# Adaptive layer norm before a quantized FFN: the inverse deviation and the bias add on GpSimd, rings of four and two

## The edit

The up bias is no longer split into three bf16 parts and added by a matmul with ones; its row is loaded once per batch, repeated over 128 partitions, and GpSimd adds it to x in place. GpSimd also computes `(var + eps) ** -0.5`, which replaces ScalarE's square root and VectorE's reciprocal and Newton step; VectorE keeps six small operations per batch instead of twelve. The x ring has four buffers instead of three, the down weight ring three instead of four, the up weight and bias rings two instead of three. The order of the first loads and some waits ahead of later loads differ. The scratch of the gate weight preparation lies elsewhere, so its waits differ.

```diff
-        xin = [mem3(arena, p * 8192, ST, H) for p in R3]
-        wdn = [mem3(arena, 24576 + p * 2048, HK, KB) for p in R4]
-        wup = [carve(arena, 32768 + p * 2048, H, F32) for p in R3]
-        bup = [arena[0:PARTS, (38912 + p * 1024) // 4:(39936 + p * 1024) // 4].bitcast(BF16) for p in R3]
-        zsb = [carve(arena, 41984 + p * 2048, S, F32) for p in range(2)]
-        col = [carve(arena, 46080 + p * 64, 9, F32) for p in R4]
-        bst = [mem3(arena, 46336 + p * 128, ST, 6) for p in range(2)]
-        mu, mv, ve, sd, rs, n1, n2, rr, shift = [[carve(arena, 46592 + n * 32 + p * 16, ST, F32) for p in range(2)]
-                                          for n in range(9)]
+        xin = [mem3(arena, p * 8192, ST, H) for p in R4]
+        wdn = [mem3(arena, 32768 + p * 2048, HK, KB) for p in R3]
+        wup = [carve(arena, 38912 + p * 2048, H, F32) for p in R2]
+        bup = [carve(arena, 43008 + p * 2048, H, F32) for p in R2]
+        zsb = [carve(hmem, p * 2048, S, F32) for p in R2]
+        col = [carve(arena, 47104 + p * 64, 9, F32) for p in R4]
+        bst = [mem3(arena, 47360 + p * 128, ST, 6) for p in R2]
+        mu, ve, n1, n2, sq, rr, shift = [[carve(arena, 47616 + n * 32 + p * 16, ST, F32) for p in R2]
+                                         for n in range(7)]
+        nhalf = carve(arena, 47872, ST, F32)
...
             def load_y(b):
                 p = profile(b)
-                sp.dma_start(wup[b % 3], wu_dn[bass.ds(p, 1)].rearrange("a p n -> p (a n)")).then_inc(in_y[b % 3], 16)
-                if b == 0:
-                    sp.wait_ge(bias_out, 16)
-                sp.dma_start(bup[b % 3], b_scr[bass.ds(p, 1)].rearrange("a r n -> (a r) n")).then_inc(in_y[b % 3], 16)
+                sp.dma_start(wup[b % 2], wu_dn[bass.ds(p, 1)].rearrange("a p n -> p (a n)")).then_inc(in_y[b % 2], 16)
+
+            def load_bias(b):
+                row = upb[bass.ds(profile(b), 1)].partition_broadcast(P).rearrange("r a n -> r (a n)")
+                sp.dma_start(bup[b % 2], row).then_inc(in_b[b % 2], 16)
 
             def load_x_in(b):
-                sp.dma_start(xin[b % 3], x[b].rearrange("(t p) h -> p t h", p=P)).then_inc(in_x[b % 3], 16)
+                sp.dma_start(xin[b % 4], x[b].rearrange("(t p) h -> p t h", p=P)).then_inc(in_x[b % 4], 16)
 
...
             load_col(0)
             load_xT(1)
             load_wd(1)
-            sp.wait_ge(bias_ok, 1)
-            sp.dma_start(b_scr, bias_part).then_inc(bias_out, 16)
+            load_bias(0)
             load_x_in(0)
             load_y(0)
             load_xT(2)
             load_wd(2)
             load_col(1)
             load_y(1)
+            load_bias(1)
             load_x_in(1)
             load_col(2)
             load_xT(3)
-            load_wd(3)
             load_x_in(2)
-            load_y(2)
             load_blocks(0, 0)
             load_col(3)
+            load_x_in(3)
+            sp.wait_ge(z_done, 1)
+            load_wd(3)
 
 
             for b in range(B):
-                if b + 3 < B:
+                if b + 4 < B:
                     sp.wait_ge(y_done, 4 * b + 4)
-                    load_y(b + 3)
-                if b + 4 < B:
                     if b + 4 == 10:
                         sp.wait_ge(prep_w, NG)
-                    if b + 4 in (11, 12):
-                        sp.wait_ge(part_tr, 4 * (b - 5))
-                    if b + 4 == 13:
-                        sp.wait_ge(prep_lo, NG)
+                    if b + 4 in (11, 12, 13):
+                        sp.wait_ge(prep_lo, b - 6)
+                    if b + 4 == 14:
+                        sp.wait_ge(part_tr, 4 * NG)
                     load_xT(b + 4)
                     load_wd(b + 4)
-                if b + 3 < B:
+                if b + 2 < B:
+                    sp.wait_ge(y_done, 4 * b + 4)
+                    load_y(b + 2)
+                    sp.wait_ge(bias_ok, 4 * b + 4)
+                    load_bias(b + 2)
+                if b + 4 < B:
                     sp.wait_ge(tr_done, 4 * b + 4)
-                    load_x_in(b + 3)
-                if b + 4 < B:
+                    load_x_in(b + 4)
                     sp.wait_ge(h_evac, 4 * b + 4)
                     load_col(b + 4)
...
+            def add_bias(b):
+                r = b % 4
+                pool.wait_ge(in_x[r], 16 * (b // 4) + 16)
+                pool.wait_ge(in_b[b % 2], 16 * (b // 2) + 16)
+                for t in range(ST):
+                    nc.gpsimd.tensor_tensor(xin[r][:, t, :], xin[r][:, t, :], bup[b % 2], ALU.add).then_inc(bias_ok, 1)
+
+            def rstd(b):
+                pool.wait_ge(var_ok, b + 1)
+                wait(pool, yn_ok, b - 1)
+                nc.gpsimd.tensor_tensor(rr[b % 2], ve[b % 2], nhalf, ALU.pow).then_inc(rstd_ok, 1)
+
+            nc.gpsimd.memset(nhalf, -0.5).then_inc(const_ok, 1)
+            add_bias(0)
+            pool.wait_ge(const_ok, 4)
+            for b in range(B):
+                if b + 1 < B:
+                    add_bias(b + 1)
+                if b + 1 in part_at:
+                    part_lower(part_at[b + 1])
+                rstd(b)
+                if b == 2:
+                    all_max(smax_ok, 1, k("smax0"), k("sall0"), sall_ok)
...
-            def std(b):
-                act.wait_ge(var_ok, b + 1)
-                nc.scalar.activation(sd[b % 2], ve[b % 2], ACT.Sqrt).then_inc(std_ok, 1)
-
...
             def stats(b):
 
-                s, r = b % 2, b % 3
-                dve.wait_ge(in_x[r], 16 * (b // 3) + 16)
+                s, r = b % 2, b % 4
                 def add(t):
+                    dve.wait_ge(bias_ok, 4 * b + t + 1)
                     dve.wait_ge(y_done, 4 * b + t + 1)
                     V.tensor_tensor(xin[r][:, t, :], psum[:, py[t % 2], :], xin[r][:, t, :], ALU.add).then_inc(y_added, 1)
 
...
                 bn(3)
 
                 dve.wait_ge(bn_done, 4 * b + 4)
-                V.tensor_tensor(mu[s], bst[s][:, :, 1], bst[s][:, :, 4], ALU.add).then_inc(ag_done, 1)
-                V.tensor_tensor(n1[s], bst[s][:, :, 1], bst[s][:, :, 4], ALU.subtract).then_inc(ag_done, 1)
-                V.tensor_tensor(n2[s], bst[s][:, :, 2], bst[s][:, :, 5], ALU.add).then_inc(ag_done, 1)
-                dve.wait_ge(ag_done, 6 * b + 2)
-                V.scalar_tensor_tensor(rr[s], n1[s], 0.25, n1[s], ALU.mult, ALU.mult).then_inc(ag_done, 1)
-                V.tensor_scalar(mv[s], mu[s], 0.5, None, ALU.mult).then_inc(ag_done, 1)
-                dve.wait_ge(ag_done, 6 * b + 4)
-                V.scalar_tensor_tensor(rs[s], n2[s], 1.0 / H, rr[s], ALU.mult, ALU.add).then_inc(ag_done, 1)
-                dve.wait_ge(ag_done, 6 * b + 6)
-                V.tensor_scalar(ve[s], rs[s], LN_EPS, None, ALU.add).then_inc(var_ok, 1)
-
-            def factors(b):
+                V.scalar_tensor_tensor(n1[s], bst[s][:, :, 1], 1.0, bst[s][:, :, 4], ALU.mult, ALU.subtract).then_inc(ag_done, 1)
+                V.scalar_tensor_tensor(n2[s], bst[s][:, :, 2], H * LN_EPS, bst[s][:, :, 5], ALU.add, ALU.add).then_inc(ag_done, 1)
+                V.scalar_tensor_tensor(mu[s], bst[s][:, :, 1], 1.0, bst[s][:, :, 4], ALU.mult, ALU.add).then_inc(ag_done, 1)
+                dve.wait_ge(ag_done, 4 * b + 1)
+                V.scalar_tensor_tensor(sq[s], n1[s], 0.25, n1[s], ALU.mult, ALU.mult).then_inc(ag_done, 1)
+                dve.wait_ge(ag_done, 4 * b + 4)
+                V.scalar_tensor_tensor(ve[s], n2[s], 1.0 / H, sq[s], ALU.mult, ALU.add).then_inc(var_ok, 1)
+
+            def shifts(b):
 
                 s = b % 2
-                dve.wait_ge(std_ok, b + 1)
-                V.reciprocal(rs[s], sd[s]).then_inc(newton, 1)
-                dve.wait_ge(newton, 4 * b + 1)
-                V.scalar_tensor_tensor(n1[s], rs[s], -0.5, rs[s], ALU.mult, ALU.mult).then_inc(newton, 1)
-                dve.wait_ge(newton, 4 * b + 2)
-                V.tensor_tensor(n2[s], n1[s], ve[s], ALU.mult).then_inc(newton, 1)
-                dve.wait_ge(newton, 4 * b + 3)
-                V.scalar_tensor_tensor(rr[s], n2[s], 1.5, rs[s], ALU.add, ALU.mult).then_inc(newton, 1)
-                dve.wait_ge(newton, 4 * b + 4)
-                V.scalar_tensor_tensor(shift[s], mv[s], -1.0, rr[s], ALU.mult, ALU.mult).then_inc(shift_ok, 1)
+                dve.wait_ge(rstd_ok, b + 1)
+                V.scalar_tensor_tensor(shift[s], mu[s], -0.5, rr[s], ALU.mult, ALU.mult).then_inc(shift_ok, 1)
 
...
             def z_mm(b):
 
                 pe.wait_ge(in_t[b % 4], 16 * (b // 4) + 16)
-                pe.wait_ge(in_z[b % 4], 16 * (b // 4) + 16)
+                pe.wait_ge(in_z[b % 3], 16 * (b // 3) + 16)
                 wait(pe, z_act, b - 1)
                 for kt in range(HK):
-                    last = T.matmul(psum[:, pz[b % 2], :], wdn[b % 4][:, kt, :], hT[b][:, kt, :],
+                    last = T.matmul(psum[:, pz[b % 2], :], wdn[b % 3][:, kt, :], hT[b][:, kt, :],
```

(64 more changed lines are left out.)

## What the kernel has to compute

```python
# conditioning: B = 16 sequences, S = 512 rows, H = 512 columns, bottleneck 128, 8 profiles
z = relu(hidden @ down_w[ids] + down_b[ids])
y = hidden + z @ up_w[ids] + up_b[ids]
mu = mean(y, -1)
var = mean(square(y - mu), -1)
h = (y - mu) * rsqrt(var + 1e-05) * ln_g[ids] + ln_b[ids]
# FFN with 16-bit activations and 4-bit weights in blocks of 32, I = 1536
hq = act_qdq(h)
up = act_qdq(hq @ lpbq_dequant(w_up).T)
gate = act_qdq(hq @ lpbq_dequant(w_gate).T)
gate = act_qdq(gate * fixed_qdq_u16(sigmoid(gate)))
o = act_qdq(gate * up)
out = x + o @ lpbq_dequant(w_down).T
```

## Baseline

| what | value |
|---|---|
| measured time, median of 3 runs | 1757.86 us (1756.65 to 1759.19) |
| profiled execution's own time | 1759.34 us |
| span of the profiled execution | 1757.5 us |
| TensorE busy over the span | 1688.0 us, 96% |
| VectorE / ScalarE / GpSimd busy | 1143.8 / 719.1 / 41.4 us |
| 20 to 40 us: TensorE, VectorE busy; DMA share | 20.00, 14.74 us; 1.03 |
| 40 to 60 us: TensorE, VectorE busy; DMA share; clock | 13.10, 18.52 us; 0.89; 0.91 |
| 60 to 80 us: TensorE, VectorE busy; DMA share; clock | 16.82, 15.60 us; 0.40; 0.76 |
| 160 to 180 us: TensorE, VectorE busy; DMA share; clock | 20.00, 16.48 us; 0.74; 1.00 |
| 200 to 220 us: TensorE, VectorE busy; DMA share; clock | 13.98, 17.22 us; 0.00; 0.91 |

### Profiler output for the unedited kernel

How to read it: one execution, slowest core, us unless ns; L and a number is a source line. 1 busy time by engine, 2 the same in 40 slices (tenths; PEclk the granted TensorE clock), 3 DMA queues, 4 the chain that set the end, 5 groups by cost and what they waited for, 6 DMA issues and landing times.

```text
span 1757.5 us, 19569 instructions
## 1 busy us (share of the span) xinstructions
PE 1688.0 (96%) x7584; PEld 763.9 (43%) x7584; DVE 1143.8 (65%) x1063; ACT 719.1 (41%) x493; POOL 41.4 (2%) x25
## 2 busy tenths in 40 slices
PE   7789889999999999999999999999599999999999
PEld 2344334444444444444444444444244444444444
DVE  4877867966566545598888888888545345445543
ACT  3376612122222222388777787777312112112110
POOL 0020000001011000000000000000000000000000
PEclk9899989999999999999999999999799999999999
DMA  9557314475646222387777777777737546565652
GB/s 340 169 189 234 101 48 171 172 224 169 189 149 205 117 95 116 123 291 247 254 254 259 248 251 255 256 253 268 282 125 293 202 167 265 191 225 204 235 209 105
DMA packets 95350, 358.07 MB, mean 204 GB/s; under 512 B 10003, under 2 KB 18755, under 8 KB 69715
## 3 DMA queue, kind: packets, MB, share of 16 engines
q1 hardware_dynamic: 86818, 340.85, 55.7%
q10 hardware_dynamic: 8496, 16.78, 2.6%
HBM read 214.57 MB, written 143.02 MB: 203 GB/s over the span
## 4 chain that ended last, share of the span: by engine, by line
PE 84%; DVE 7%; DMA 4%; ACT 2%; issue 2%; SPq 0%; POOL 0%; POOLq 0%; ACTq 0%; DVEq 0%
PE psum L1182 19%; PE psum L1183 19%; PE psum L1184 19%; PE psum L1233 7%; PE psum L1235 6%; PE psum L1234 6%; DMA hmem<-up_scr 4%; PE psum L1126 3%; PE psum L1114 3%; PE psum L1125 1%; DVE hmem L1062 1%; DVE arena L1050 1%; PE psum L1134 1%; DVE hmax L804 1%; ACT arena L643 1%
## 5 line engine op out<-in xcount | busy, mean ns | idle before, releaser
L554 ACT ACTIVATE arena<-psum 128x2048 f32<-128x2048 f32 x95 | 178.1, 1875 | 414.6 <-PE psum L1184 414.6
L1182 PE MATMUL psum<-arena,wg_hi 128*128 128x512 f16 x768 | 292.0, 380 | 7.9 <-DVE arena L852 7.9
L1183 PE MATMUL psum<-arena,wg_hi 128*128 128x512 f16 x768 | 291.8, 380 | 0.0
L1184 PE MATMUL psum<-arena,wg_lo 128*128 128x512 f16 x768 | 291.8, 380 | 0.0
L1182 PE MATMUL psum<-arena,hmem 128*128 128x512 f16 x768 | 291.1, 379 | 0.0
L1183 PE MATMUL psum<-arena,hmem 128*128 128x512 f16 x768 | 291.1, 379 | 0.0
L1184 PE MATMUL psum<-arena,hmem 128*128 128x512 f16 x768 | 291.1, 379 | 0.0
L1233 PE MATMUL psum<-hmem 128*128 128x512 f16 x752 | 285.1, 379 | 3.9 <-DVE hmem L1055 3.9
L1234 PE MATMUL psum<-hmem 128*128 128x512 f16 x752 | 285.0, 379 | 0.0
L1235 PE MATMUL psum<-hmem 128*128 128x512 f16 x752 | 285.0, 379 | 0.0
L856 DVE TENSOR_REDUCE gmax<-arena 128x1 f32<-128x2048 f32 (+1 forms) x48 | 109.7, 2286 | 196.4 <-ACT arena L554 196.4
(11 more groups left out here) (150 smaller groups left out, 1784.7 us busy)
## 6 DMA issues: line engine op xcount, KB each, us to landing
gate_scr<-arena SPq DMA_DIRECT2D x48, 1024.0 KB, 3.9
hmem<-gate_scr SPq DMA_DIRECT2D x48, 1024.0 KB, 7.6
up_scr<-arena SPq DMA_DIRECT2D x47, 1024.0 KB, 4.8
hmem<-g_scr SPq DMA_DIRECT2D x48, 512.0 KB, 5.2
hmem<-up_scr SPq DMA_DIRECT2D x24, 1024.0 KB, 6.6
arena<-up_scr SPq DMA_DIRECT2D x24, 1024.0 KB, 8.6
hmem<-xT_in SPq DMA_DIRECT2D x16, 1024.0 KB, 6.4
arena<-x_in SPq DMA_DIRECT2D x16, 1024.0 KB, 5.5
```

Source lines behind the costliest of these rows:

```text
L554: nc.scalar.activation(raw[m % 2], half1[m % 2], ACT.Copy).then_inc(done[m % 2], 1)
L1182: T.matmul(half[m % 2][:, o, :], hi, ah, start=(kt == 0), stop=False)
L1183: T.matmul(half[m % 2][:, o, :], hi, al, start=False, stop=False)
L1184: last = T.matmul(half[m % 2][:, o, :], lo, ah, start=False, stop=(kt == HK - 1))
```

## Expected

Only the conditioning changes, bounded by TensorE from 131 to 202 us and paced by VectorE from 60 to 103 us. Savings of 9, 6 and 1 us less 8 us at the start turn 1757.9 into 1750 us, 8 in 10 between 1742 and 1761.

## On the chip

The edit cost 1.1% of the run time.

The changed kernel takes 1776.62 us (median of 4 runs, 1775.81 to 1778.81) against 1758.53 us for the kernel before on the same chip: a ratio of 1.0106, 95% interval 1.0094 to 1.0118. It is slower by 18 us. The profiled execution has a span of 1774.0 us against 1757.5 us. All of it is lost in the conditioning: the first gate matmul on the chain of waits stands at 247.92 us, before it stood at 229.72 us.

What follows compares the result with a forecast made beforehand.

Steps and rivals of the forecast that it cites:

- savings of 16 us: Conditioning: 9 us from 131 to 202 us, 6 us from 60 to 103 us, about 1 us from ScalarE's stretch and tail.
- a loss of 8 us at the start: Late loads and GpSimd's order move batch 3's first add from 59.85 us to about 68 us.
- The mechanism: At the start, GpSimd adds batch 2's bias before batch 1's power; VectorE gets batch 1's shift only near 49 us.
- the late loads: Shared queue at the start: fourth down weight lands at about 39 us, batch 2's bias row at 43.5 us.
- seven batches save 9 us: From 131 to 202 us TensorE bounds; without the bias matmul a batch takes about 9.4 us instead of 10.67 us.
- the power to run beside one of VectorE's maxima: From batch 2 on, the power, without a row, was taken as shorter than the 2.28 us maximum beside it.
- The rival: Power of about 4 us: VectorE waits some 1.7 us per batch, 1764 us; slower by over 0.2% had chance 0.14.

## Review

### Why the prediction was wrong

The prediction was 1750 us, from savings of 16 us less a loss of 8 us at the start; the kernel took 1776.62 us, against 1758.53 us before, outside the range of 1742 to 1761.

**The main cause.** GpSimd works in order, and the power of a batch stood behind the bias adds of the next batch, which waited for a bias row that came late. With these two swapped and nothing else changed the kernel took 1752.37 us. With the order kept, but rows loaded for the first two batches only and used again for all others, so that none was late, it took 1753.26 us. Either one takes away some 25 us (the ratio to the kernel before is 0.9961 and 0.9965, that of the changed kernel 1.0106), which is the whole loss of 18 us and part of the gain that it hid. The first leaves all loads in place, so the added loads are not what made the kernel slower. In the changed kernel GpSimd waited 74.6 us for rows and VectorE up to 15.1 us at once for a shift; batch 1 was normalized 13.0 us late, batch 8 23.2 us late.

**The mechanism was seen, but only at the start.** The prediction said that GpSimd adds batch 2's bias before it computes batch 1's power, that the row lands at about 43.5 us and that the shift of batch 1 comes near 49 us. The row landed at 45.6 us, the adds took 4.93 us instead of 4.1, the shift came at 51.71 us. The prediction put the loss at the first add of batch 3 at 8 us; it was 13.8 us (73.65 against 59.85 us). The row's 2 us are a slip in units: the loads were counted in pieces of 1024 KB as 1 MB, the throughput in GB/s. Worked out in one unit, the same throughput gives 40.4 us for the fourth down weight and 45.4 us for the row; z of batch 3, which needs that weight, began at 40.76 us. The terms that were too small are the row (2 us later), the adds (0.8 us longer), TensorE at 0.68 of its full clock in 40 to 60 us instead of 0.91, and 1.47 us in which VectorE now waits for GpSimd's maximum of the weight scales. The other part of the start's loss, the late loads, was there as well: without any adds the same point stood at 65.17 us, 5.3 us late, with z of batch 3 starting at 40.94 us, 4.7 us late, where the forecast had its weight land at 39 us.

**The step that failed: seven batches save 9 us.** The prediction costed the steady batches by busy times: TensorE 9.4 us, VectorE below it. It took the power to run beside one of VectorE's maxima, so that nothing waited for it, and carried the adds ahead of the power, which it had seen at the start, no further. In the changed kernel the variance of batch 9 was ready at 173.1 us, the maximum ended at 175.3 us, and the power ended at 178.9 us. By those busy times no engine was too busy, but a loop through several of them was too long. The issue of the bias row of batch 11 waits in SyncE's order for the evacuation of batch 8 (done at 174.0 us); the row is issued at 178.9 and lands at 183.1 us; four adds end at 188.2, the power of batch 10 at 189.2 us; then come the shift, the normalization, the transposes and the evacuation of batch 10, which lets the row of batch 13 be issued. From the normalization of batch 8 to that of batch 10 this took 21.9 us for two batches. From batch 8 to 13 a batch took 10.67 us against 10.68 before, so the 1.3 us and more that the matmul gave back were spent in full; that the two times are so close is chance, since different things set them. With the power first a batch took 8.97 us. Between batches 4 and 8 the same order cost 10 us more, where GpSimd also subtracts the lower parts of the gate weights (4.07 us) ahead of the power: the power of batch 5 ended at 120.9 us. These four batches took 66.7 us, with the power first 57.4 us, before the change 56.6 us.

**The rival named the right place and the wrong reason.** The prediction's strongest case against itself was a power of about 4 us. The power took 1.02 us, and put alone into the kernel before, with the bias left a matmul, it made that kernel faster, 1748.90 us against 1759.44 us. A wait ahead of an operation does what a long operation would do.

**The saving was right in kind, and too small.** The prediction gave 16 us for the matmuls and small operations. Without the adds (the up bias left out of the result, the rows still loaded), and with the loads' loss of 5 us at the start still in it, the kernel took 1740.46 us, 19 us less than before. A steady batch came down by 1.7 us, not 1.27: a pair of passes of the up weight matmul took 1.06 us behind a bias matmul and some 0.92 us without one (3.69 us for the four tiles), on top of the 0.32 us of the bias matmul itself. The power part alone gave 11 us, where about 4 had been expected before that run.

**Stretched small operations: real, and not the cause of the loss.** VectorE's small operations are held while GpSimd adds. Its timeline in the changed kernel, with a row of GpSimd's, shows two of them with adds on GpSimd from 161.36 to 166.28 us, and again where no add runs before 173.00 us:

```profile
162.65 1.23 DVE L778 SCALAR_TENSOR_TENSOR arena<-arena 128x4 f32<-128x4 f32 x1
...
163.99 1.12 DVE L782 SCALAR_TENSOR_TENSOR arena<-arena 128x4 f32<-128x4 f32 x1
...
172.65 0.16 DVE L778 SCALAR_TENSOR_TENSOR arena<-arena 128x4 f32<-128x4 f32 x1
...
172.92 0.16 DVE L782 SCALAR_TENSOR_TENSOR arena<-arena 128x4 f32<-128x4 f32 x1
173.00 2.28 DVE L792 TENSOR_REDUCE hmax<-hmem 128x1 f32<-128x2048 f32 x1
173.00 4.94 POOL L472 TENSOR_TENSOR arena<-arena 128x512 f32<-128x512 f32 x4 [5.71 <-DMA arena<-up_b]
```

In the changed kernel the five ahead of the power sum to 37.6 us; at 0.16 us each they would be 13 us. They count as busy: VectorE was busy 19.66 us from 180 to 200 us. But they are held only while GpSimd adds or subtracts, and the power stands behind that work in GpSimd's order. In single batches it did cost time: in batch 3 the maximum behind the held operations ended at 86.9 us, the power at 85.8 us. With one aggregating instruction per tile in their place, none of them held, VectorE was busy 13.30 us in that stretch, waited for the power instead, and the kernel took 1778.33 us, as long as the changed one. So the wait for the row makes up the loss without any stretch. The kernel without the stretch was ahead for a time, by 5.65 us at batch 8, and had lost that by batch 11; why it was slower from there to batch 11 was not looked into.

**What stays open.** With the power first the kernel is 12 us slower than without the adds. Most of it arises while VectorE quantizes the gate weights and GpSimd adds at the same time. It isn't the waits for rows that are left (10.0 us in all), since the kernel with no row to wait for took 1753.26 us as well. How it divides between adds held by VectorE and VectorE's operations held by adds was not tried. Nor was the stretch tried without the late row: both changes that took away the wait for the row took away most of the stretch as well.

### What to carry to other kernels

An engine that works in order should run what others wait for first and what can wait last: look at every wait that a new operation brings ahead of an old one, and at what releases it, before adding up busy times. A stage is bounded by its longest loop through engines and queues as well as by its busiest engine; write that loop down with its DMA issue in it. When a change has two halves, price them apart: here one was worth 11 us alone, and the other cost 30 us beside it.

### What the runs showed of the hardware that was not expected

- VectorE and GpSimd held each other up where both read two operands from SBUF. With the power first, four adds beside VectorE's 2048-wide quantization took 9.12 us instead of 4.96 us, and VectorE's second operation 3.24 us instead of 2.29 us. These are rows of GpSimd's and VectorE's timelines of that kernel:

```profile
54.93 4.96 POOL L472 TENSOR_TENSOR arena<-arena 128x512 f32<-128x512 f32 x4
...
75.49 9.12 POOL L472 TENSOR_TENSOR arena<-arena 128x512 f32<-128x512 f32 x4
```

```profile
76.70 2.28 DVE L741 TENSOR_TENSOR hmem<-hmem 128x2048 int16<-128x2048 f32 x1
79.01 3.24 DVE L743 TENSOR_TENSOR hmem<-hmem 128x2048 f32<-128x2048 int16 x1
```

  A 128x4 operation waited for a whole add, over 1.1 us instead of 0.16. The adds of PSUM to SBUF (0.69 us), the statistics (0.68 us) and the maxima (2.28 us) beside the same GpSimd adds were not longer. The Trainium skill, GPSIMD Engine Reference, section 8 Key points, says that GpSimd shares its SBUF interfaces with VectorE, with contention for instructions in a 2-port mode or with two SBUF inputs; the trace agrees for two SBUF inputs; a 2-port mode was not looked at. A held instruction here took up to about as long as the one that held it: 3.88 us for a 128x4 operation beside a subtract of 4.08 us.
- Four 128x512 fp32 adds on GpSimd take 4.94 us, a 128x2048 subtract with an f16 result 4.07 us. The Trainium skill, GPSIMD Engine Reference, section 3.1 Elementwise — side-by-side cycle accounting, has 4497 ns for a 2048-wide fp32 add; no run here has that form in one instruction.
- A power on 128x4 takes 1.02 us on GpSimd, against 0.38 us for a maximum over the partitions of one column.
- GpSimd lost time around the partition maximum, before it and after it. In the kernel with the power first the configuration instruction of that maximum stands at 60.1 us and the maximum itself at 65.74 us, 5.6 us later. In the changed kernel they stand at 62.4 and 72.17 us, 9.8 us apart, though the input was there at 69.92 us, and the adds behind the maximum start at 79.52 us, 7 us after it. The Trainium skill, GPSIMD Engine Reference, section 2.1 Instruction dispatch, has about 6 us for the first call to freshly loaded code; the 5.6 us agree with it in size, the 7 and the 9.8 us are longer. In the kernel before the change GpSimd had been waiting 47.3 us for its input, and the maximum started at 57.70 us, 0.14 us after the input was done at 57.56 us.
